# Small transposes moved from TensorE to VectorE in a fused mixture-of-experts and feed-forward kernel

## Chip, cores and metric

One core of one Trainium2 chip. The metric is the time of one execution on the device, in microseconds (us); smaller is better. Times below come from two timed runs and from one profiled execution of the kernel.

## What is computed

2048 tokens of 128 features pass through a routed mixture of 8 experts (top 2 by softmax) with a shared expert, then through a feed-forward layer with 16 blocks of 32 hidden units (top 4 blocks by a second softmax), with a residual. Cut to what matters:

```python
logits = (x @ wt.T + repeat(g @ wg.T)) / 2
w = softmax(logits); top2, idx = top_k(w, 2); top2 /= top2.sum()
gp, up = leaky(x @ w_gate[e]), x @ w_up[e]             # 8 experts of 64 hidden units
y = sum over the two chosen e of top2 * ((gp * up) @ w_down[e])
y = y + leaky(x @ sw_gate) * (x @ sw_up) @ sw_down     # shared expert, 128 hidden units
prob = softmax(y @ w_router + b_router); blocks = top_k(prob, 4)
h = relu(y @ w1.T + b1), kept only in the 4 chosen blocks of 32
out = x + h @ w2.T + b2
```

## The kernel before

Features lie on partitions and tokens along the rows; the host hands `x` over transposed. The tokens are cut into 4 groups of 512 (`g` or `f`), each of 4 tiles of 128. To keep precision at the one-pass matmul type (`f32r`), each operand is split into a high part, rounded by ScalarE, and a low part, the difference, made by GpSimd or VectorE; a product is three matmuls into one PSUM bank: high x high, low x high, high x low (`product`, L831 to L834).

Per group there are five hidden chunks (`c` = 0 shared, 1 to 4 two experts each): `gate` and `up` on TensorE, `gates` on ScalarE, `times_up` on VectorE. For the experts the routing weight of each hidden unit comes from a small matmul: `weight(g, c)` (L933) multiplies a 0/1 table `sel_w` with `w_row`, a tile that holds the weights with experts on partitions and tokens along the row, high part in rows 0 to 7, low part in rows 8 to 15. `times_weight` on VectorE multiplies that into `gu`; `h_high` (ScalarE) and `h_low` (GpSimd) split the result and `down` makes `y`. `y_high` and `y_low` split `y` and `router2(g)` makes the logits of the second router with tokens on partitions; its bias is added by a matmul of `ones` with `br_sb` in full `f32`, which the compiler builds as two instructions (L963). `pick(g, 0..9)` on VectorE finds the four best blocks; its last step writes `rest`, in which chosen blocks hold 2.0. Then `ffn_up`, `penalise(f, c)` (L1009, which adds a huge negative penalty to unchosen blocks and the bias `b1`), `relus`, `relu_low`, `ffn_down` and `result`.

Routing decisions are made with tokens on partitions and used with tokens along the row. So `w_tok` and `rest` have to be turned. TensorE does it: `turn_weights(g)` (L877) and `turn_penalties(f)` (L974) are four transposes of a 128x16 tile each, against an identity `ident` that is loaded by its own transfer, into 16 rows of a PSUM bank. ScalarE then copies the 16 rows to SBUF: `w_rows(g)` (L311), and `pen_rows(f)` (L346), which makes the penalty in the same instruction by a scale, a bias `pen_top` and a relu.

`route(part, 0..20)` on VectorE is the first router's decision, for group 0 (part 0) and for groups 1 to 3 together (part 1). Each engine works through a list written out by hand; all order between engines is by semaphores with constant values. SP's list issues the loads in the order x group 0, two pieces of `w_in`, x group 1, identity, `select`, x group 2, `w_down`, x group 3, `w1`, `w2`, and then waits for each result and stores it. ScalarE issues the other loads. TensorE begins with 12 idle matmuls on a cleared tile (`run_idle`, L1039).

Of the kernel before, what the change touches and what calls it, by code (L numbers as in the profile page):

```python
# [6 lines left out]
HID, NB = 512, 16  # L7
# [13 lines left out]
WT, WR, B2, WG, COND, BR, EYE, IOTA, SMALL_COLS = (sum((E, NB, 1, E, B, NB, B, E)[:i]) for i in range(9))  # L21
# [5 lines left out]
def build(nc: bass.Bass, x_t, w_in, w_down, w1_t, w2_t, small, eye, select, out):  # L27
# [4 lines left out]
    with ctx:  # L32
# [13 lines left out]
        ident = sb("ident", [128, 128])  # L46
        sel_sb = sb("sel_sb", [NB + 2, SEL_COLS])
        wt_sb, wr_sb, b2_sb = small_sb[:, WT:WR], small_sb[:, WR:B2], small_sb[:, B2:WG]
        wg_sb, cond_sb, br_sb = small_sb[:, WG:COND], small_sb[:, COND:BR], small_sb[:, BR:EYE]
# [9 lines left out]
        w_tok = sb("w_tok", [128, TILES, 2 * E], f32r)  # L59
# [3 lines left out]
        b1_hi = sb("b1_hi", [NB + 2, HID], f32r)  # L63
# [11 lines left out]
        ones = sb("ones", [128, 128])  # L75
        bdiag = sb("bdiag", [128, B, E])
        pen_top = sb("pen_top", [128, 1])
# [15 lines left out]
        y_bank, o_bank, turn_bank = bank[6], bank[7], bank[4]  # L93
# [27 lines left out]
        def pen_bank(f):  # L121
            return bank[3] if f == GROUPS - 1 else turn_bank

        def out_bank(f):
            return y_bank if f == GROUPS - 1 else o_bank

        def w_row_bank(g):
            return y_bank if g == 0 else bank[5]

        def logits(b, first_tile, tiles, n):  # L130
# [5 lines left out]
        STEPS1, STEPS2 = 18, 8  # L136
# [3 lines left out]
        small_in, eye_in, sel_in, wdn_in, w1_in, w2_in = (  # L140
            sem(n) for n in ("small_in", "eye_in", "sel_in", "wdn_in", "w1_in", "w2_in"))
# [9 lines left out]
        count_ready, w_tok_ready, w_turned, w_row_ready = (sem(n) for n in (  # L151
            "count_ready", "w_tok_ready", "w_turned", "w_row_ready"))
# [4 lines left out]
        gu_done, h_done, y_lo_ready, r_lo_ready, out_done, d2_ready, pen_ready = (sem(n) for n in (  # L157
            "gu_done", "h_done", "y_lo_ready", "r_lo_ready", "out_done", "d2_ready", "pen_ready"))
# [15 lines left out]

        block = ctx.enter_context(nc.Block())

        @block.sync
        def _(sp):
# [10 lines left out]
            sp.dma_start(ident[:, :], eye).then_inc(eye_in, 16)  # L189
# [16 lines left out]
        def _(pool):  # L206
# [23 lines left out]
            def clear():  # L230
                p.memset(ones[:, :], 1.0).then_inc(ones_ready, 1)
                p.memset(bdiag[:, :, :], 0.0).then_inc(zeros_ready, 1)
                p.memset(sel_w[:, :].bitcast(f32), 0.0).then_inc(zeros_ready, 1)
                p.memset(w_row[:, :].bitcast(f32), 0.0).then_inc(zeros_ready, 1)

            def pads():
                p.memset(pen_row[0][:, :].bitcast(f32), 1.0).then_inc(pad_ready, 1)
                p.memset(pen_row[1][:, :].bitcast(f32), 1.0).then_inc(pad_ready, 1)
                p.memset(sel_p[:, :].bitcast(f32), 0.0).then_inc(pad_ready, 1)
                p.memset(cand[:, :, NB:], -1.0).then_inc(pad_ready, 1)  # L240
                p.memset(pen_top[:, :], 2.0 ** 127).then_inc(pad_ready, 1)

            def blocks():
                pool.wait_ge(b1_hi_ready, 1)
                pool.wait_ge(pad_ready, 5)
                p.tensor_tensor(sel_p[0:NB + 2, :], sel_sb[:, SEL_P:LAST_B1], b1_hi[:, :].bitcast(f32),
                                ALU.subtract).then_inc(sel_p_ready, 1)


            clear()  # L250
            pads()
# [3 lines left out]
            win_low(4)  # L255
            x_low(1)
            x_low(2)
            x_low(3)
            later_low(0)
            h_low(0, 0)  # L260
# [3 lines left out]
            h_low(0, 4)  # L264
            later_low(1)
            blocks()
            h_low(1, 0)
            h_low(1, 1)
            h_low(1, 2)
            h_low(1, 3)  # L270
            h_low(1, 4)
            h_low(2, 0)
            later_low(2)
            h_low(2, 1)
            h_low(2, 2)
# [8 lines left out]
        def _(act):  # L284
# [22 lines left out]
            def w_rows(g):  # L307
                act.wait_ge(w_turned, g + 1)
                if g == 0:
                    act.wait_ge(zeros_ready, 3)  # L310
# [934 lines left out]
```

## Time and profile before

| | |
|---|---|
| median of 2 runs | 96.02 us (95.99 to 96.05) |
| the profiled execution, whole | 96.14 us |
| its span, first to last instruction | 94.3 us |
| granted TensorE clock over the span | 1.00 |
| instructions | 1395 |
| bytes moved by DMA | 3.90 MB |

The span is what the profile shows; the 1.84 us between it and the profiled execution's own time lie outside. Engines are named PE (TensorE matmul), PEld (TensorE weight load), DVE (VectorE), ACT (ScalarE), POOL (GpSimd) and SP. A matmul's stated duration contains its way through the array, so consecutive ones overlap: their start times give the rate. L12 is line 12 of the kernel.

### The profile page before, as it was taken

The numbers are of one execution on the slowest core, as the hardware profiler recorded it, in microseconds if no ns is written. First come the engines' busy times: TensorE is split into PE (matmuls) and PEld (weight loads), VectorE is DVE, ScalarE is ACT, GpSimd is POOL, SyncE is SP. The second block draws the span as 40 slices with busy tenths as digits, with TensorE's granted clock in tenths as the row PEclk, the third lists the DMA queues.
The fourth block names the chain that finished last, engine by engine and source line by source line (L and its number), as shares of the span: only waits on it lengthen the run. The fifth ranks groups of instructions, "written<-read, shape, count | busy, mean of one in ns | idle before, by whom it ended". The sixth has DMA issues, their size and how long they took to land.

```text
span 94.3 us, 1395 instructions
## 1 busy us (share of the span) xinstructions
PE 89.3 (95%) x430; PEld 71.4 (76%) x430; DVE 61.0 (65%) x193; ACT 47.0 (50%) x89; POOL 40.8 (43%) x43
## 2 busy tenths in 40 slices
PE   5988999999999999999999999999999999999960
PEld 4767889888868887678787888887888888877730
DVE  0067992899895989525537767576769715954860
ACT  0583996374775184591964720844442524119500
POOL 7939489578397031099980790045500000000000
PEclk9999999999999999999999999999999999999999
DMA  1999700000000000000000000000030000200023
GB/s 26 224 347 303 277 1 0 0 0 10 0 0 0 0 0 0 0 3 7 0 0 0 0 0 0 0 0 0 7 115 0 0 0 0 111 0 0 32 79 111
DMA packets 2769, 3.90 MB, mean 41 GB/s; under 512 B 441, under 2 KB 1465, under 8 KB 2763
## 3 DMA queue, kind: packets, MB, share of 16 engines
q1 hardware_dynamic: 2187, 3.39, 11.2%
q10 hardware_dynamic: 576, 0.44, 1.6%
q8 instruction: 3, 0.05, 0.2%
q14 instruction: 3, 0.02, 0.1%
HBM read 2.78 MB, written 1.05 MB: 41 GB/s over the span
## 4 chain that ended last, share of the span: by engine, by line
PE 81%; DVE 6%; DMA 5%; issue 2%; POOL 1%; ACT 1%; ACTq 0%; DVEq 0%
PE bank L832 12%; PE bank L833 12%; PE bank L834 12%; DMA small_sb<-small 5%; PE bank L950 4%; PE bank L1009 4%; PE bank L1022 4%; PE bank L1028 4%; PE bank L1023 4%; PE bank L945 4%; PE bank L944 4%; PE bank L933 3%; PE bank L845 3%; PE bank L839 3%; DVE h L565 2%
## 5 line engine op out<-in xcount | busy, mean ns | idle before, releaser
L227 POOL TENSOR_TENSOR h_lo<-h,h_hi 128x512 fp32r<-128x512 f32 x19 | 24.3, 1294 | 23.1 <-ACT h_hi L327 23.1
L318 ACT ACTIVATE act_g<-bank 128x512 f32<-128x512 f32 x20 | 11.8, 594 | 9.5 <-PE bank L834 9.5
L353 ACT ACTIVATE r_hi<-bank 128x512 fp32r<-128x512 f32 x16 | 9.2, 592 | 12.8 <-PE bank L1009 12.6
L565 DVE TENSOR_TENSOR h<-bank,gu 128x512 f32<-128x512 f32 x16 | 11.0, 686 | 5.7 <-PE bank L933 5.5
L327 ACT ACTIVATE h_hi<-h 128x512 fp32r<-128x512 f32 x20 | 12.3, 625 | 4.7 <-DVE h L565 4.7
L832 PE MATMUL bank<-x_hi,win_hi 128*128 128x512 f32 x36 | 14.6, 406 | 0.0
L833 PE MATMUL bank<-x_hi,win_lo 128*128 128x512 f32 x36 | 14.2, 395 | 0.0
L834 PE MATMUL bank<-x_lo,win_hi 128*128 128x512 f32 x36 | 14.1, 392 | 0.0
L574 DVE SCALAR_TENSOR_TENSOR r_lo<-bank,r_hi 128x512 fp32r<-128x512 f32 x16 | 10.8, 683 | 3.4 <-ACT r_hi L353 3.3
L557 DVE TENSOR_TENSOR gu<-bank,act_g 128x512 f32<-128x512 f32 x16 | 10.8, 682 | 1.4 <-PE bank L834 1.3
L832 PEld LDWEIGHTS bank<-x_hi,win_hi 128*128 128x128 f32 x36 | 6.8, 188 | 2.3 <-issue 0.9
L950 PE MATMUL bank<-h_lo,wdn_hi 128*128 128x512 f32 x20 | 8.0, 400 | 0.1
L834 PEld LDWEIGHTS bank<-x_lo,win_hi 128*128 128x128 f32 x36 | 6.8, 188 | 1.5
L945 PE MATMUL bank<-h_hi,wdn_lo 128*128 128x512 f32 x20 | 7.9, 396 | 0.0
L944 PE MATMUL bank<-h_hi,wdn_hi 128*128 128x512 f32 x20 | 7.9, 394 | 0.0
L833 PEld LDWEIGHTS bank<-x_hi,win_lo 128*128 128x128 f32 x36 | 6.8, 188 | 1.2
L933 PE MATMUL bank<-w_row,sel_w 128*128 128x512 f32 x16 | 6.5, 405 | 0.0
L1022 PE MATMUL bank<-r_hi,w_hi 128*128 128x512 f32 x16 | 6.4, 401 | 0.0
L832 PE MATMUL bank<-y_hi,w_hi 128*128 128x512 f32 x16 | 6.3, 396 | 0.0
L834 PE MATMUL bank<-y_lo,w_hi 128*128 128x512 f32 x16 | 6.3, 396 | 0.0
L1023 PE MATMUL bank<-r_hi,w_lo 128*128 128x512 f32 x16 | 6.3, 394 | 0.0
L833 PE MATMUL bank<-y_hi,w_lo 128*128 128x512 f32 x16 | 6.3, 394 | 0.0
(115 smaller groups left out, 162.9 us busy)
## 6 DMA issues: line engine op xcount, KB each, us to landing
x_raw<-x_t SPq DMA_DIRECT2D x4, 256.0 KB, 5.9
out<-x_raw SPq DMA_DIRECT2D x3, 256.0 KB, 2.1
w_raw<-w_t SPq DMA_DIRECT2D x2, 256.0 KB, 7.0
win_raw<-w_in ACTq DMA_DIRECT2D x3, 128.0 KB, 4.7
wdn_raw<-w_down SPq DMA_DIRECT2D x1, 320.0 KB, 6.5
win_raw<-w_in SPq DMA_DIRECT2D x2, 128.0 KB, 4.4
out<-x_raw SPq DMA_DIRECT2D x2, 128.0 KB, 1.9
sel_sb<-select SPq DMA_DIRECT2D x1, 108.0 KB
```

The source lines that it names most:

```text
L227: p.tensor_tensor(h_lo[g % 2][:, c, :], h[g % 2][:, c, :], h_hi[g % 2][:, c, :].bitcast(f32), ALU.subtract).then_inc(h_lo_ready, 1)
L318: a.activation(act_g[:, c, :], g_bank(g, c)[:, :], ACT.Prelu, alpha=LEAK).then_inc(gate_ready, 1)
L327: a.activation(h_hi[g % 2][:, c, :], h[g % 2][:, c, :], ACT.Copy).then_inc(h_hi_ready, 1)
L557: v.tensor_tensor(h[g % 2][:, c, :] if c == 0 else gu[g % 2][:, c - 1, :], u_bank(g, c)[:, :], act_g[:, c, :], ALU.mult).then_inc(gu_done, 1)
L565: v.tensor_tensor(h[g % 2][:, c, :], w_bank[:, :], gu[g % 2][:, c - 1, :], ALU.mult).then_inc(h_done, 1)
L574: v.scalar_tensor_tensor(r_lo[:, c, :], z_bank(f, c)[:, :], 0.0, r_hi[:, c, :].bitcast(f32), ALU.max, ALU.subtract).then_inc(r_lo_ready, 1)
L832: t_.matmul(dst, w_hi, m_hi, start=True, stop=False)
L833: t_.matmul(dst, w_lo, m_hi, start=False, stop=False)
L834: return t_.matmul(dst, w_hi, m_lo, start=False, stop=stop)
L944: t_.matmul(y_bank[:, :], wdn_hi[:, at], h_hi[g % 2][:, c, :], start=(c == 0), stop=False)
L945: t_.matmul(y_bank[:, :], wdn_lo[:, at], h_hi[g % 2][:, c, :], start=False, stop=False)
L950: last = t_.matmul(y_bank[:, :], wdn_hi[:, at], h_lo[g % 2][:, c, :], start=False, stop=(c == MC - 1))
```

## The change

- **Weights.** `w_tok` is padded to 32 columns per tile. `turn_weights(g)` moves to VectorE: one instruction turns the 32x32 squares of a 128x128 tile (four tiles of 32 columns), each within its own quadrant of 32 partitions. So the weights of tokens 0 to 31 of a tile land on partitions 0 to 31, those of tokens 32 to 63 on partitions 32 to 63, and so on. GpSimd (`spread_weights(g)`) writes them into the 512 columns of `w_row`, multiplied with a 0/1 table so that each quadrant keeps only its own 32 tokens.
- **Selections.** `sel_w` and `sel_p` hold their rows four times, once per quadrant; the `select` input has 128 rows in place of 18. The identity and its transfer go.
- **Penalties.** `pick` gets two more steps: 10 makes the penalty from `rest` (below 1.5, times -2^126) into `pen_tok`, 11 turns it on VectorE. `pen_rows(f)` is four ScalarE copies, one per quadrant. `turn_penalties` and its PSUM banks go.
- **Router bias.** VectorE splits it once into two rows (`bias`), and the matmul with `ones` is of the one-pass type.
- **Lists.** The lists of ScalarE, VectorE, GpSimd and TensorE are written anew. Group 0's first products come ahead of the first router; `ffn_up(0, 1)` and `(0, 0)` come earlier; `result(2)` comes behind the last `relu_low`; ScalarE takes `x_high(1)` and `x_high(2)` ahead of `win_high(4)` and `gates(0, 1)`. `run_idle` has 10 matmuls in place of 12.

```diff
@@ SP
             load_x(1)
-            sp.dma_start(ident[:, :], eye).then_inc(eye_in, 16)
             sp.dma_start(sel_sb[:, :], select).then_inc(sel_in, 16)
             load_x(2)
@@ GpSimd
+            def spread_weights(g):
+                pool.wait_ge(w_turned, g + 1)
...
+                turned = w_turn[:, g * TG * Q:(g + 1) * TG * Q].rearrange("p (t r) -> p t r", r=Q)
+                own = small_sb[:, QUAD:IOTA]
+                p.tensor_tensor(group(w_row, g).rearrange("p (t q r) -> p t q r", t=TG, r=Q),
+                                turned.unsqueeze(2).to_broadcast([128, TG, QUADS, Q]),
+                                own.unsqueeze(1).unsqueeze(3).to_broadcast([128, TG, QUADS, Q]),
+                                ALU.mult).then_inc(w_row_ready, 1)
...
-                p.memset(w_row[:, :].bitcast(f32), 0.0).then_inc(zeros_ready, 1)
+                p.memset(w_tok[:, :, :].bitcast(f32), 0.0).then_inc(zeros_ready, 1)
@@ the list of GpSimd
             x_low(1)
             x_low(2)
+            win_low(4)
             x_low(3)
+            h_low(0, 0)
+            spread_weights(0)
             later_low(0)
...
+            h_low(1, 0)
             later_low(1)
+            later_low(2)
+            spread_weights(1)
+            spread_weights(2)
             h_low(1, 1)
@@ ScalarE
-            def w_rows(g):
...
             def pen_rows(f):
...
-                a.activation(pen_row[f % 2][0:NB, :], pen_bank(f)[0:NB, :], ACT.Relu, scale=-(2.0 ** 126),
-                             bias=pen_top[0:NB, :]).then_inc(pen_row_ready, 1)
+                to = pen_row[f % 2].rearrange("p (t r) -> p t r", t=TG)
+                for q in range(QUADS):
+                    last = a.activation(to[quadrant(q), :, quadrant(q)],
+                                        pen_turn[f % 2][quadrant(q), :].rearrange("p (t r) -> p t r", t=TG), ACT.Copy)
+                last.then_inc(pen_row_ready, 1)
@@ the list of ScalarE
             win_high(3)
+            gates(0, 0)
+            x_high(1)
+            x_high(2)
             win_high(4)
+            gates(0, 1)
             exp1(0)
...
             relus(2, 2)
+            relus(2, 3)
             pen_rows(3)
-            relus(2, 3)
@@ VectorE
+            def turn_weights(g):
+                dve.wait_ge(w_tok_ready, 2 if g == 0 else 4)
+                v.transpose(w_turn[:, g * TG * Q:(g + 1) * TG * Q],
+                            w_tok[:, g * TG:(g + 1) * TG, :].rearrange("p t e -> p (t e)").bitcast(f32))\
+                    .then_inc(w_turned, 1)
...
+                elif n == 10:
+                    after(9)
+                    v.tensor_scalar(pen_tok[g % 2][:, :, 0:NB], rest[:, :, 0:NB], 1.5, -(2.0 ** 126),
+                                    ALU.is_lt, ALU.mult).then_inc(step2, 1)
+                elif n == 11:
+                    after(10)
+                    v.transpose(pen_turn[g % 2][:, :], pen_tok[g % 2].rearrange("p t e -> p (t e)"))\
+                        .then_inc(pen_turned, 1)
...
+            def bias():
+                dve.wait_ge(small_in, 16)
+                v.tensor_copy(br_last[:, :], small_sb[:, BR_LAST:EYE]).then_inc(br_ready, 1)
+                dve.wait_ge(br_ready, 1)
+                v.tensor_tensor(br_hl[:, :], small_sb[:, BR:BR_LAST], br_last[:, :].bitcast(f32), ALU.subtract)\
+                    .then_inc(br_ready, 1)
@@ the list of VectorE
             clear_warm()
-            routers_high()
-            router1_low()
             x0_low()
             win0_low()
             condition()
+            routers_high()
+            router1_low()
+            times_up(0, 0)
             route(0, 0)
...
+            times_up(0, 1)
             route(0, 20)
+            turn_weights(0)
             times_up(0, 2)
             route(1, 0)
             route(1, 1)
+            bias()
             route(1, 2)
             times_up(0, 3)
             route(1, 3)
+            times_weight(0, 1)
@@ TensorE
-            def turn_weights(g):
...
-            def turn_penalties(f):
...
                 t_.matmul(logits(y_bank, 0, TG, NB)[:, :, 0, :], ones[:, :],
-                          br_sb.unsqueeze(1).to_broadcast([128, TG, NB]),
+                          br_hl[:, :].unsqueeze(1).to_broadcast([128, TG, NB]),
@@ the list of TensorE (the first router and condition stood behind first_hi(0, 1))
-            run_idle(12)
+            run_idle(10)
             conditions()
+            first_hi(0, 1)
             first_hi(0, 0)
+            first_lo(0, 0)
+            first_lo(0, 1)
+            first_hi(1, 1)
+            first_hi(1, 0)
+            first_lo(1, 0)
+            gate(0, 2)
             route_group(0, 0)
             route_condition(0)
+            route_group(1, 1)
             first_lo(1, 1)
             up(0, 2)
+            gate(0, 3)
             gate(0, 4)
             route_group(1, 2)
             route_group(1, 3)
             route_condition(1)
+            up(0, 3)
+            gate(1, 0)
             weight(0, 1)
             up(0, 4)
+            gate(1, 1)
             weight(0, 2)
...
             router2(3)
+            ffn_up(2, 2)
+            ffn_up(3, 1)
             ffn_up(3, 0)
+            penalise(2, 2)
             ffn_up(2, 3)
             ffn_down(2, 0)
+            ffn_down(2, 1)
+            penalise(2, 3)
             ffn_up(3, 2)
             ffn_down(2, 2)
+            ffn_down(2, 3)
             penalise(3, 0)
```

## Rows read from the trace of the kernel before

**Rows 1.** The page's first part: busy time, share of the span, instructions.

```profile
PE 89.3 (95%) x430; PEld 71.4 (76%) x430; DVE 61.0 (65%) x193; ACT 47.0 (50%) x89; POOL 40.8 (43%) x43
```

**Rows 2.** Busy time by stretch: length, each engine's busy time, clock, DMA share, GB/s.

```profile
5.99:91.08 85.09, 84.63 (x416) 68.04 (x416) 59.58 (x188) 44.78 (x86) 36.52 (x30) 1.00 0.09 30
16.00:28.00 12.00, 11.89 (x54) 9.44 (x55) 10.50 (x28) 7.06 (x13) 8.48 (x8) 1.00 0.01 2
```

**Rows 3.** Waits of the engines: waited for; total us, times, longest.

```profile
PEld bank L950 <- POOL h_lo L227: 0.5, 1, 0.5
```

**Rows 4.** Chain of waits: start us, us, what.

```profile
13.39 0.34 PE bank L839 x4
13.73 0.44 PE bank L845 x4
...
29.06 0.44 PE bank L877 x4
...
30.29 0.27 PE bank L963 x2
...
31.92 0.24 PE bank L832
...
39.92 0.37 PE bank L832
```

**Rows 5.** Groups of instructions on TensorE: busy us, mean ns; idle before.

```profile
L877 PE MATMUL bank<-ident,w_tok 128*16 128x128 f32 x16 | 2.4, 272 | 0.0
L974 PE MATMUL bank<-ident,rest 128*16 128x128 f32 x16 | 2.4, 272 | 0.0
```

**Rows 6.** The beginning: the warm-up's weight loads (min/median/max ns), timelines of VectorE, TensorE.

```profile
L1039 PEld LDWEIGHTS bank<-warm x12: 187/330/333, 1.1 to 4.9; 128*128 128x128 f32 x12
...
6.54 0.95 DVE L658 TENSOR_TENSOR win_lo<-win_raw,win_hi 128x256 fp32r<-128x256 f32 x1
...
8.25 0.22 DVE L479 TENSOR_REDUCE l<-bank 128x32 f32<-128x64 f32 x1 [0.49 <-PE bank L866]
...
13.34 0.18 DVE L549 TENSOR_TENSOR w_tok<-bank,w_tok 128x32 fp32r<-128x32 f32 x1
...
16.66 0.36 DVE L479 TENSOR_REDUCE l<-bank 128x96 f32<-128x192 f32 x1 [1.95 <-PE bank L866]
...
5.99 0.73 PE L890 MATMUL bank<-x_hi,win_hi 128*128 128x512 f32 x2
...
7.83 0.38 PE L866 MATMUL bank<-bdiag,ones 128*128 128x32 f32 x2 [0.33 <-DVE bdiag L664]
```

**Rows 7.** Groups of instructions on VectorE, and one line of its timeline.

```profile
L557 DVE TENSOR_TENSOR gu<-bank,act_g 128x512 f32<-128x512 f32 x16 | 10.8, 682 | 1.4 <-PE bank L834 1.3
...
L593 DVE TENSOR_REDUCE l<-bank 128x64 f32<-128x128 f32 x4 | 1.2, 291 | 6.4 <-PE bank L963 6.4
...
L522 DVE TENSOR_SCALAR den<-den 128x12 f32<-128x12 f32 x1 | 1.1, 1084 | 0.0
...
L615 DVE SCALAR_TENSOR_TENSOR cand<-s 128x64 f32<-128x64 f32 x4 | 0.9, 224 | 0.1
...
L522 DVE TENSOR_SCALAR den<-den 128x4 f32<-128x4 f32 x1 | 0.2, 159 | 0.0
...
22.55 1.08 DVE L522 TENSOR_SCALAR den<-den 128x12 f32<-128x12 f32 x1
```

**Rows 8.** Groups of instructions on ScalarE.

```profile
L346 ACT ACTIVATE pen_row<-bank,pen_top 16x512 fp32r<-16x512 f32 x4 | 2.7, 675 | 5.0 <-PE bank L974 5.0
...
L337 ACT ACTIVATE e<-d 128x64 f32<-128x64 f32 x4 | 1.0, 254 | 2.4 <-DVE d L600 2.4
```

**Rows 9.** Groups of instructions on GpSimd, and one line of its timeline.

```profile
L227 POOL TENSOR_TENSOR h_lo<-h,h_hi 128x512 fp32r<-128x512 f32 x19 | 24.3, 1294 | 23.1 <-ACT h_hi L327 23.1
...
22.32 1.29 POOL L227 TENSOR_TENSOR h_lo<-h,h_hi 128x512 fp32r<-128x512 f32 x1 [0.37 <-ACT h_hi L327]
```

**Rows 10.** The page: GB/s in 40 slices, and the select table's transfer.

```profile
GB/s 26 224 347 303 277 1 0 0 0 10 0 0 0 0 0 0 0 3 7 0 0 0 0 0 0 0 0 0 7 115 0 0 0 0 111 0 0 32 79 111
...
sel_sb<-select SPq DMA_DIRECT2D x1, 108.0 KB
```

**Rows 11.** The end: timelines of VectorE, ScalarE and TensorE (start us, us).

```profile
77.43 0.29 DVE L593 TENSOR_REDUCE l<-bank 128x64 f32<-128x128 f32 x1 [2.27 <-PE bank L963]
...
83.16 0.16 DVE L630 MATCH_REPLACE8 rest<-top,cand 128x20 f32<-128x20 f32 x1
...
84.91 0.68 ACT L346 ACTIVATE pen_row<-bank,pen_top 16x512 fp32r<-16x512 f32 x1 [1.94 <-PE bank L974]
...
89.97 1.09 PE L1028 MATMUL bank<-r_lo,w_hi 128*128 128x512 f32 x4
```

More of the change, by code:

```diff
@@ L18, with build @@
 LEAK = 0.01
-WT, WR, B2, WG, COND, BR, EYE, IOTA, SMALL_COLS = (sum((E, NB, 1, E, B, NB, B, E)[:i]) for i in range(9))
+WT, WR, B2, WG, COND, BR, BR_LAST, EYE, QUAD, IOTA, SMALL_COLS = (
+    sum((E, NB, 1, E, B, NB, NB, B, 4, E)[:i]) for i in range(11))
+Q = 32
+QUADS = 128 // Q
 SEL_W, SEL_P, LAST_B1, SEL_COLS = (sum((EC * 128, HID, HID)[:i]) for i in range(4))
-def build(nc: bass.Bass, x_t, w_in, w_down, w1_t, w2_t, small, eye, select, out):
+def build(nc: bass.Bass, x_t, w_in, w_down, w1_t, w2_t, small, select, out):
     f32, f32r = mybir.dt.float32, mybir.dt.float32r
@@ L436, in _ @@
             gates(3, 3)
+            pen_rows(1)
+            h_high(3, 0)
+            relus(1, 0)
+            relus(1, 1)
+            exp2(2)
             h_high(3, 1)
@@ L823, in _ @@
             relu_low(3, 3)
+            result(2)
             last_result(0)
@@ L1137, in _ @@
+            ffn_down(0, 0)
             weight(3, 2)
-            down(2, 4)
-            penalise(0, 3)
-            ffn_up(1, 0)
             up(3, 3)
-            ffn_down(0, 0)
-            up(3, 4)
-            gate(3, 4)
-            ffn_up(2, 1)
+            ffn_up(1, 1)
             router2(2)
-            turn_penalties(1)
-            weight(3, 3)
             ffn_down(0, 1)
             penalise(1, 0)
+            penalise(1, 1)
+            weight(3, 3)
             ffn_down(0, 2)
+            up(3, 4)
@@ L1152, in _ @@
             ffn_down(0, 3)
-            ffn_up(1, 1)
-            penalise(1, 1)
-            weight(3, 4)
+            gate(3, 4)
             down(3, 0)
+            ffn_up(1, 3)
             ffn_up(1, 2)
             penalise(1, 2)
+            ffn_up(2, 1)
+            penalise(1, 3)
+            weight(3, 4)
+            ffn_down(1, 0)
+            ffn_down(1, 1)
             down(3, 1)
             down(3, 2)
+            ffn_down(1, 2)
             down(3, 3)
-            ffn_up(1, 3)
-            penalise(1, 3)
@@ L1223, with quadrants @@
     b1 = arr(L0_ffn_b1).reshape(1, HID)
+    bias = arr(L0_ffn_b_router).reshape(1, NB)
+    def quadrants(a):
+        return np.tile(rows(a, Q), (QUADS, 1))
     arrays = {
```

416 lines of the change are left out of this document (178 added, 238 removed).

## The prediction

> **What bounds the kernel now.** I read the page's busy line first: TensorE is busy in 95% of the span, VectorE in 65%, ScalarE in 50%, GpSimd in 43% [rows 1]. A busy share alone doesn't make a bound, so the next view is the table of stretches: from the first real matmul at 5.99 us [rows 6] to about the end of the last, 89.97 + 1.09 [rows 11], 85.09 us long, TensorE is busy for 84.63 us [rows 2]. The waits agree: the longest of TensorE's weight loads on a compute engine after the start come to 0.5 us in all, for `h_lo` from GpSimd [rows 3]. So nearly each microsecond that leaves TensorE's list leaves the span, as long as its inputs come that much earlier too. The second look is at who comes next. Between 16 and 28 us VectorE is busy for 10.50 of 12.00 us [rows 2]: it is the only stage with a near second. A matmul's own duration (about 0.4 us) overlaps with the next, so the price on the path is read from the chain of waits, where a 512-column matmul advances it by 0.23 to 0.24 us [rows 4].
>
> **What leaves TensorE.** The weights are turned in four groups of four transposes and so are the penalties: 16 and 16 instructions [rows 5]. On the chain four of them take 0.44 us [rows 4], so eight groups are 8 x 0.44 = 3.5 us. The router bias of the second router is two instructions per group that take 0.27 us together on the chain [rows 4], in four groups. It becomes one instruction on the one-pass type. The trace has none of 64 columns; four one-pass matmuls of 16 or 8 columns take 0.34 to 0.44 us [rows 4], so about 0.11 us each; a 512-column one is 0.24. Bounds of the saving are 4 x 0.03 and 4 x 0.18 us; I take 4 x 0.16 = 0.65 us, since 64 columns are nearer to 16 than to 512. Together 4.15 us. The selection matmuls (`weight`, `penalise`) contract over 128 rows before and after and move 512 columns: no change, whether 16 or 80 of those rows hold anything. Two idle matmuls fewer at the start cost nothing: the last of the twelve loads starts at 4.9 us [rows 6], a microsecond before the first real matmul can start on ScalarE's copies at 5.99. The warm weight loads take 330 ns at the median and 187 at the least [rows 6]: TensorE was at 1.2 GHz (a full granted clock on the page notwithstanding) until the last of the warm-up, and then at 2.4 GHz. With ten it is idle some 0.4 us longer before the work starts.
>
> **What VectorE gets.** Eight transposes of 128x128 (32x32 squares), four penalty comparisons of 128x64 and two bias instructions. No transpose stands in its rows. From below the 128x64 sum that reads 128 elements is 0.29 us, from above a 128x512 product is 0.68 us [rows 7]; I take 0.3, since the number of elements decides in these rows. The comparison is like the 128x64 instruction at 0.22 us, a bias one about 0.16 us [rows 7]. Sum: 8 x 0.3 + 4 x 0.22 + 2 x 0.16 = 3.6 us. With 61 us busy before it has room on the whole (64.6 of some 91). In the first stage it has less, below.
>
> The Trainium skill ("VectorE: DVE Perf Modes", The three transpose paths) gives 311 ns for a 128x128 bf16 transpose in 32x32 blocks on VectorE, and says that only TensorE does a full 128x128. By that figure the eight would be an estimated 2.5 us of VectorE's time in place of the 2.4 above. Nothing in this trace shows one.
>
> **What ScalarE and GpSimd get.** ScalarE loses four weight-row copies. A penalty row was one 0.68 us instruction and is now four on 32 rows and 128 columns; the smallest ScalarE instruction of the trace (64 columns) is 0.25 us [rows 8], so about 1.0 to 1.1 us per group, 0.4 more. ScalarE is half idle; this matters only where a group's penalties are late, which is the last group. GpSimd gets four spreading products of 128x512, by the row of the same size 1.29 us each [rows 9], 5.2 us more, and drops the clear of `w_row` at the start, which held nothing up. Its selection `blocks` keeps 512 columns on more rows, no dearer. Its queue matters: behind `spread_weights(1)` and `(2)` stand all the `h_low` of group 1.
>
> **The first stage, worked through.** Start: `first_lo(0, 0)` now follows two matmuls directly and needs `win_lo`, whose VectorE instruction starts at 6.54 and takes 0.95 us [rows 6]. In the new order VectorE does it some 0.25 us earlier, so it ends about 7.25 and TensorE stands idle for about 0.5 us. Before, TensorE lost about as much up to 7.83, waiting for the condition table [rows 6]. Even. From 7.25 on TensorE has 3 + 2 + 2 first products, `gate(0, 2)`, the first router part and its condition (0.79 and 0.38), and the first routing decision can begin at about 10.9 us in place of 8.25 [rows 6]. Before, its chain ended in `w_tok` at 13.52, 5.3 us after its start [rows 6]; the new list keeps one product within it, so it ends near 16.1, is turned by 16.4 and spread by GpSimd by 17.8. TensorE has 0.79 + 0.47 + 3 x 0.70 + 2 x 0.79 + 0.30 + 2 x 0.70 = 6.6 us between the condition at 10.8 and `weight(0, 1)`, which it reaches at 17.4 to 17.5: a stall of 0.35 us. Then VectorE has some 2.7 us of work (a product, three routing steps, two bias instructions, a product) before `times_weight(0, 1)` ends near 19.9, and `weight(0, 2)`, due at 19.5, waits another 0.4 us. By my addition VectorE then runs without a gap to `y_low(0)` at 29.3, and `router2(0)` is due at 29.6: no further stall, with 0.3 us in hand. I add 0.75 us in all.
>
> **Inputs.** The select table grows from 18 rows (108 KB) [rows 10] to 128 rows, 786 KB, and the 64 KB identity goes: 614 KB more stand in SP's queue ahead of `load_x(2)`, `w_down`, `load_x(3)`, `w1`, `w2`. In the loading stretch the rate is 224 to 347 GB/s by slices of 2.36 us [rows 10]. Summed up, 1.41 MB are in at 7.07 us. `x_2` is complete with 1.66 MB, so near 7.9 us before; with 2.28 MB now, at the 303 GB/s of the next slice, near 9.9, and `x_3` (2.87 MB) near 11.9. `x_high(3)` comes up at about 12.5. ScalarE's list now has `x_high(2)` ahead of `gates(0, 1)`, which `gate(0, 3)` needs at 12.8; `x_2` may land as late as 11.2 for that. I cost it at nothing; TensorE's work on group 0 hides it.
>
> **The end.** Before, from the second router's last result (77.43) to the last `match_replace` (83.3) lie 5.9 us, with the turned row written on ScalarE at 84.91 [rows 11]. This holds a result and two relu instructions; the steps alone add to about 3.4 us. Now 0.24 for the comparison, 0.35 for the transpose and 1.1 for four copies follow: 5.1 us. TensorE has nine `ffn_up` and `ffn_down` items of 3 matmuls (0.70 us each) and two `penalise` after `router2(3)`, 6.8 us, before `penalise(3, 0)`. Hidden, though ScalarE's `relus(2, 3)` stands ahead of `pen_rows(3)` and leaves about 0.2 us. `result(2)` and its 256 KB store now come just before the last halves; the store can delay their landing by a few tenths. I keep that for the range.
>
> **Sum.** Span 94.3 - 3.5 - 0.65 + 0.75 = 90.9 us. The profiled execution took 96.14, 1.84 above its span; the median is 96.02, 0.12 below it. 90.9 + 1.84 - 0.12 = 92.6 us.
>
> **Rivals.**
> - A. The order hides the two stalls, and the old wait for `h_lo` goes too: 92.6 - 0.75 - 0.25 = 91.6; with 0.51 in place of 0.44 us a group 91.2 or a little under (behind two groups the next matmul takes 0.37 in place of 0.24 us on the chain [rows 4], 0.07 for each). For it: TensorE has other work that could be in front. Against: the routing chain starts 2.6 us later.
> - B. VectorE becomes the bound from 16 to 30 us. Added there are two transposes and the bias, 0.9 us, and 0.4 us of worse gaps, with 0.3 in hand in my addition: 1.0 to 1.5 us more, 93.6 to 94.1. For it: 10.50 of 12.00 us busy. Against: VectorE's 1.95 us idle before 16.66 [rows 6] is now filled.
> - C, the one that ends on the other side: the new VectorE instructions wait for GpSimd. The add on `den` takes 159 ns on 4 elements a row, and 1084 ns on 12 beside an `h_lo` of GpSimd, with whose end it ends (22.55 + 1.08 against 22.32 + 1.29) [rows 7, 9]; that is 0.92 us for each. Slower by 2% is 97.9, 5.3 us above my number, so six of the new instructions on the path would decide it; there are 14, and GpSimd is busier than before. Six at their full price give 98.1. Against: GpSimd is idle after its last `h_low`, so the end is free of it, and only the first stage lacks room: one or two waits there give 93.5 to 94.4 (case B's upper end). The Trainium skill ("GPSIMD Engine Reference", Specifications) says that GpSimd's SBUF interfaces are shared with VectorE and contend with two-port modes and with two SBUF inputs; the trace agrees with 1084 against 159 ns, but many two-input instructions in it run at their usual price beside GpSimd.
> - D. The 614 KB do more than hide: at the lowest slice's 224 GB/s `x_2` comes at 11.0 and `x_3` at 13.6, 1.1 us after ScalarE wants it, and `route_group(1, 3)` waits for `x_lo` about 1 us: 93.6. For it: the select table's rows are now on all partitions and its transfer is the longest of all. Against: the rate was above 300 in the middle of the loading.
> - E. The shorter warm-up lets TensorE begin, or stay for some microseconds, at 1.2 GHz: seven matmuls at 0.2 us more are 1.5 us, 94.1.
>
> **How the numbers follow.** Forecast 0.45 (92.0 to 93.2), A 0.20, B 0.20, C 0.05, D 0.05, E 0.05. The range from 91.2 (all of A) to 94.4 (B with one wait of C) leaves out less than 2 in 10. Faster by over 2% means below 94.1; 2% is about what a measurement of this kernel can tell from no change. Below it lie the forecast, A, most of B and D and half of E: 0.87. Within 2%: the rest of B, D, E and part of C, 0.09. Slower: C, 0.04.
>
> **What would show it.** TensorE busy near 80.5 us between its first and last real matmul, no gap over 0.5 us after 8 us except at `weight(0, 1)` and `weight(0, 2)`; a transpose on VectorE at 0.3 us and none at 1 us on the path; `w_row` of group 0 near 17.8; the last `pen_row` before TensorE asks. I am wrong if VectorE is over 90% busy from 16 to 30 with TensorE below 95% there (B), if transposes stand at 1 us (C), if ScalarE waits for `x_raw` past 11 us (D), or if matmuls after 6 us are 0.43 us apart (E).

## The result and the profile after

| | before | after |
|---|---|---|
| median of all executions | 96.07 us (10 executions) | 93.1 us (11 executions, 91.76 to 93.62) |
| profiled execution, whole | 96.14 us | 92.12 us |
| span | 94.3 us | 90.3 us |

The ratio is 0.961 with a 95% interval of 0.9554 to 0.9666: faster, by a little under 4%. The forecast was 92.6 us, a ratio of 0.964. The executions of both kernels fall into two groups, 95.9 to 96.1 (six) and 97.6 to 98.1 (four) before, 91.8 to 92.1 (five) and 93.1 to 93.6 (six) after, so that the median before lies in the lower group and the median after at the edge of the upper one, and between the lower groups the gain is 4.1 us.

The page of the profile after, part 1 as in [rows 1], and its DMA rate as in [rows 10]:

```profile
PE 85.0 (94%) x392; PEld 68.7 (76%) x392; DVE 64.3 (71%) x207; ACT 47.3 (52%) x97; POOL 43.0 (48%) x48
...
GB/s 19 209 367 410 405 94 0 0 0 7 4 0 0 0 0 0 0 0 4 0 0 7 0 0 0 0 0 0 4 0 116 7 0 116 0 0 0 0 81 152
```

Stretches of the run after, as [rows 2] (length, busy times of TensorE, its loads, VectorE, ScalarE, GpSimd, clock, DMA share, GB/s):

```profile
6.37:87.06 80.69, 80.18 (x382) 65.41 (x380) 62.59 (x204) 44.69 (x94) 40.59 (x34) 1.00 0.09 35
16.00:28.00 12.00, 11.49 (x50) 8.67 (x49) 11.22 (x34) 7.03 (x14) 7.95 (x7) 1.00 0.01 2
```

From its first to its last real matmul TensorE was busy for 84.63 of 85.09 us before [rows 2], and for 80.18 of 80.69 us now. That stretch is 4.40 us shorter; it begins 0.38 us later, the part behind it is 3.2 us in both, and so the span falls by 4.0 us. In the stage from 16 to 28 us TensorE gave up 0.4 us (11.49 against 11.89) and VectorE rose from 10.50 to 11.22: the near second came nearer.

The chain of waits after, against [rows 4] (start us, us, what):

```profile
30.70 0.35 PE bank L886 x4
31.05 0.44 PE bank L891 x4
31.49 0.13 PE bank L998
```

No transposes stand in it, and the router bias (L998) takes 0.13 us in place of 0.27. The groups on the other engines, against [rows 7 to 9] (busy us, mean ns):

```profile
L535 DVE TENSOR_SCALAR den<-den 128x4 f32<-128x4 f32 x1 | 1.2, 1233 | 0.0
L569 DVE STREAM_TRANSPOSE w_turn<-w_tok 128x128 f32<-128x128 f32 x4 | 1.2, 307 | 0.1
L658 DVE STREAM_TRANSPOSE pen_turn<-pen_tok 128x128 f32<-128x128 f32 x4 | 1.2, 306 | 0.1
...
L654 DVE TENSOR_SCALAR pen_tok<-rest 128x64 f32<-128x64 f32 x4 | 0.7, 187 | 0.0
L535 DVE TENSOR_SCALAR den<-den 128x12 f32<-128x12 f32 x1 | 0.7, 744 | 0.0
```

```profile
L363 ACT ACTIVATE pen_row<-pen_turn 32x128 fp32r<-32x128 f32 x16 | 4.9, 306 | 1.8 <-DVE pen_turn L658 1.7
```

```profile
L249 POOL TENSOR_TENSOR w_row<-w_turn,small_sb 128x512 fp32r<-128x512 f32 x4 | 4.3, 1064 | 2.3 <-DVE w_turn L569 2.3
```

The VectorE transpose takes 0.307 us (0.3 was taken), the comparison 0.187 (0.22), the spread on GpSimd 1.06 (1.29), and four penalty copies are 1.25 us from first to last (1.0 to 1.1). The prices were sound to 0.25 us. But the small add on `den` takes 1.23 us on 4 elements a row, against 0.159 in [rows 7].

### The profile page after: what moved, and what is told of

It is laid out like the page before. It is cut to its first block, busy times and chain, and to the rows that moved or that the text cites. A ratio compares the mean times of both kernels' runs of the same rounds, so it can differ in the third digit from the quotient of the medians.

```text
span 90.3 us, 1336 instructions
## 1 busy us (share of the span) xinstructions
PE 85.0 (94%) x392; PEld 68.7 (76%) x392; DVE 64.3 (71%) x207; ACT 47.3 (52%) x97; POOL 43.0 (48%) x48
## 4 chain that ended last, share of the span: by engine, by line
PE 83%; DVE 7%; DMA 6%; issue 1%; ACTq 0%; DVEq 0%
PE bank L880 13%; PE bank L882 13%; PE bank L881 12%; DMA small_sb<-small 6%; PE bank L984 5%; PE bank L978 5%; PE bank L979 5%; PE bank L968 4%; PE bank L1027 4%; PE bank L1040 4%; PE bank L1046 4%; PE bank L1041 4%; PE bank L891 2%; PE bank L886 2%; DVE den L535 1%; PE bank L925 1%
```

## The experiments

Fastest executions of the kernel before agree between the four groups of runs (95.99, 96.12, 96.01, 95.85), and those of the changed kernel too (91.76, 91.93), so where an interval is missing or too wide for a difference under 1 us, fastest executions are compared and this is said.

**One transpose in place of four (kernel before).** What a group of transposes costs.

```diff
-                for t in range(TG):
+                for t in range(1):
                     last = t_.transpose(w_row_bank(g)[0:2 * E, ...
-                for t in range(TG):
+                for t in range(1):
                     last = t_.transpose(pen_bank(f)[0:NB, ...
```

> The kernel before with one transpose in place of four in each of the eight groups on TensorE; ScalarE copies only the 128 columns that are turned, so the tokens of the other three tiles of each group go without expert weights and without their penalties. Theory 1 (TensorE's queue is the bound, each transpose costs 0.11 us of it): 24 x 0.11 = 2.6 us less, about 93.4 us. Rival (the groups stood in the shade of VectorE's or GpSimd's work in part): less than 1.5 us gained, 94.5 or more.

Measured: 95.32 us median, ratio 0.9823 (0.9777 to 0.9868); the profiled execution took 94.25. By the ratio that is 1.7 us, between the two expectations. The waits and the end of TensorE's work in this run:

```profile
PE bank L832 <- ACT act_g L318: 0.6, 1, 0.6
```

```profile
88.06 1.09 PE L1028 MATMUL bank<-r_lo,w_hi 128*128 128x512 f32 x4
```

TensorE ends at 89.15 in place of 91.06 [rows 11], 1.9 us earlier, and 0.6 us have turned into a wait for ScalarE (`act_g`, before `gate(2, 4)`) that the transposes had covered. 1.9 + 0.6 = 2.5 us for 24 transposes is 0.104 us each: the price of [rows 4] (0.44 for four) is right. The run also shows that in the old list a part of it doesn't come out. One transpose per group is still there, so what the group costs the matmul behind it isn't in this price.

**The bias in two passes again (changed kernel).**

```diff
-        br_last, br_hl = sb("br_last", [128, NB], f32r), sb("br_hl", [128, NB], f32r)
+        br_last, br_hl = sb("br_last", [128, NB]), sb("br_hl", [128, NB])
-... logits(y_bank, 0, TG, NB)[:, :, 0, :], ones[:, :],
+... logits(y_bank, 0, TG, NB)[:, :, 0, :], ones[:, :].bitcast(f32),
```

> The changed kernel with the router bias matmul on full f32 again (two instructions per group), everything else the same. Theory 1: 4 x (0.25 - 0.11) = 0.6 us more than the changed kernel (about 92.5 against 91.9). Rival (these matmuls are short and lie in a gap): no difference.

Measured: 93.04 us median, ratio 0.9657 (0.9584 to 0.973); fastest 92.48, against 91.76 to 91.93: 0.55 to 0.7 us, as theory 1 says. The ratio alone would not show it.

**The old lists with the new mechanism.** The same transposes, spreads and penalties as the changed kernel, in the lists of the kernel before.

```diff
@@ the list of GpSimd: that of before, with
             later_low(0)
             h_low(0, 0)
+            spread_weights(0)
...
             blocks()
+            spread_weights(1)
+            spread_weights(2)
@@ the list of VectorE: that of before, with
             route(0, 20)
+            turn_weights(0)
...
             route(1, 20)
+            turn_weights(1)
+            turn_weights(2)
+            bias()
...
             pick(g, 9)
+            pick(g, 10)
+            pick(g, 11)
@@ the lists of ScalarE and TensorE: those of before without w_rows and turn_*
```

> The changed kernel's transposes, spreads, penalties and bias, but in the four lists of the kernel before: each turn and spread stands directly behind what it needs, nothing else is moved. Theory 1 (what left TensorE is what was gained, the lists only keep it full): 92.0 to 93.0 us. Rival (the new lists carry the gain, or without them VectorE's and GpSimd's new work lands on the path): 94 us or more.

Measured: 103.27 us median, ratio 1.073 (1.0632 to 1.0828): slower than before by 7%, and theory 1 is wrong here. TensorE's wait, GpSimd's timeline in front of it, and the granted clock by stretches (the last three numbers: clock, DMA share, GB/s):

```profile
PE bank L968 <- POOL w_row L249: 2.6, 1, 2.6
```

```profile
14.02 1.30 POOL L218 TENSOR_TENSOR x_lo<-x_raw,x_hi 128x512 fp32r<-128x512 f32 x1 [0.33 <-ACT x_hi L315]
15.28 1.56 POOL L229 TENSOR_TENSOR wdn_lo<-wdn_raw,wdn_hi 128x640 fp32r<-128x640 f32 x1
16.78 1.28 POOL L234 TENSOR_TENSOR h_lo<-h,h_hi 128x512 fp32r<-128x512 f32 x1
18.00 1.07 POOL L249 TENSOR_TENSOR w_row<-w_turn,small_sb 128x512 fp32r<-128x512 f32 x1
```

```profile
16.00:17.00 1.00, 0.53 (x5) 0.36 (x4) 0.40 (x2) 0.00 (x0) 1.00 (x2) 1.00 0.00 0
...
18.00:19.00 1.00, 0.00 (x0) 0.00 (x0) 0.00 (x0) 0.00 (x0) 1.00 (x2) 0.50 0.00 0
...
22.00:23.00 1.00, 1.00 (x4) 0.81 (x3) 0.49 (x1) 0.00 (x0) 0.66 (x1) 0.50 0.00 0
...
24.00:25.00 1.00, 1.00 (x6) 0.82 (x5) 0.78 (x2) 0.06 (x1) 0.00 (x0) 0.95 0.00 0
```

GpSimd does `x_low(3)`, `later_low(0)` and `h_low(0, 0)` first; `w_row` is ready at 19.07, and TensorE has waited 2.6 us. While it waited the granted clock fell to 0.50, which is 1.2 GHz, and it stayed there with TensorE fully busy until about 24 us: matmuls 0.43 us apart in place of 0.23. From 19.1 to 24 that is some 11 matmuls at 0.2 us more, 2.2 us lost behind a wait of 2.6. The same run has a second such place: TensorE waits 1.65 us for `y_lo` before `router2(0)`, until 35.70, and the granted clock is at 0.50 from 37.7 to 41.2 us.

**The spreads ahead in GpSimd's list.** One cause of the last run by itself.

```diff
+            spread_weights(0)
             later_low(0)
             h_low(0, 0)
-            spread_weights(0)
...
+            spread_weights(1)
+            spread_weights(2)
             later_low(1)
             blocks()
-            spread_weights(1)
-            spread_weights(2)
```

> The run with the old lists, but GpSimd spreads the weights of group 0 ahead of later_low(0) and h_low(0, 0), and those of groups 1 and 2 ahead of later_low(1) and blocks. In the old lists TensorE waited 2.59 us for w_row at 16.5 to 19.1 us, its clock fell to half from 17.4 to 24 us, and the time was 102.3 us. Theory (the new work's place in one queue made the wait, and the wait the slow clock): 2.6 us of wait and about 3.4 us of slow clock go: 95.5 to 97 us. Rival (the old lists are unfit throughout, or the clock falls for another reason): 99 us or more.

Measured: 96.49 us median, fastest 95.01, against 102.31 with the spreads behind: 7.3 us from the places of three instructions in one queue, so the theory holds, and the fastest is 0.5 us below its range. The other three executions took 96.48 to 96.77 us with a mean clock of 0.98, the profiled one (96.50) among them. Its waits:

```profile
PE bank L886 <- DVE y_lo L590: 0.9, 1, 0.9
PEld bank L1027 <- ACT pen_row L363: 0.8, 2, 0.5
...
PE bank L880 <- ACT act_g L334: 0.8, 1, 0.8
...
PEld bank L984 <- POOL h_lo L234: 0.6, 1, 0.6
```

So the change splits up, by the fastest executions, of which this run has one: the mechanism, placed so in the old lists, gives 1.0 us of the 4.1 (96.0 to 95.0), and the new lists give the other 3.1 (95.0 to 91.9). The waits above, 0.9 + 0.8 + 0.8 + 0.6 = 3.1 us, are what the new lists had to fill; that they gained it there, wait by wait, is argued from this sum and not tested. Another placing in the old lists might give more than 1.0 us.

**Each VectorE transpose twice.** Whether VectorE's work as such costs time.

```diff
+                v.transpose(spare[:, :], w_tok[:, g * TG:(g + 1) * TG, :] ...)
                 v.transpose(w_turn[:, g * TG * Q:(g + 1) * TG * Q], ...
+                    v.transpose(spare[:, :], pen_tok[g % 2] ...)
                     v.transpose(pen_turn[g % 2][:, :], ...
```

> The changed kernel with each of the eight VectorE transposes issued twice (the first into an unused tile): 8 x 0.25 = 2 us more work on VectorE, 0.25 us of it on the last group's chain and 0.25 ahead of the first weights. Theory 1 (VectorE has room): at most 0.5 us more than the changed kernel, from those two places. Rival B (VectorE sets the pace in the first stage and where penalties are made): 1 us or more.

Measured: 92.88 us median, ratio 0.9634 (0.9561 to 0.9706); fastest 92.14, 0.2 to 0.4 us above the changed kernel. Theory 1 holds: 2 us more of VectorE cost about 0.3 us, so VectorE's sum of work does not set the pace, and rival B is out in that sense.

**`den` in PSUM.** The VectorE instruction that stretched most.

```diff
-        den = sb("den", [128, TILES])
+        at_den = at_thin + 4 * TILES + E
+        den = o_bank[:, at_den:at_den + TILES]
```

> The changed kernel with the small tile den of the first router in PSUM in place of SBUF. In the changed kernel the add on den took 1233 and 744 ns beside GpSimd, 159 alone. Theory (VectorE instructions that read only SBUF wait for GpSimd, and that delay carries TensorE's 0.51 us wait before up(0, 3)): the add falls to about 0.16 us, the wait goes, 0.3 to 0.6 us faster than the changed kernel. Rival (the delay is the instruction's own or is hidden): no difference in time.

The place in the changed kernel (timelines of VectorE, GpSimd and TensorE), and then the same instruction with `den` in PSUM:

```profile
13.18 1.23 DVE L535 TENSOR_SCALAR den<-den 128x4 f32<-128x4 f32 x1
...
15.80 0.68 DVE L578 TENSOR_TENSOR gu<-bank,act_g 128x512 f32<-128x512 f32 x1
```

```profile
13.07 1.31 POOL L218 TENSOR_TENSOR x_lo<-x_raw,x_hi 128x512 fp32r<-128x512 f32 x1
```

```profile
15.68 0.44 PE L912 MATMUL bank<-bdiag,ones 128*128 128x96 f32 x2
16.63 0.47 PE L880 MATMUL bank<-x_hi,win_hi 128*128 128x512 f32 x1 [0.51 <-DVE gu L578]
```

```profile
L536 DVE TENSOR_SCALAR bank<-bank 128x12 f32<-128x12 f32 x1 | 0.2, 170 | 0.0
...
L536 DVE TENSOR_SCALAR bank<-bank 128x4 f32<-128x4 f32 x1 | 0.2, 151 | 0.0
```

Measured: 90.92 us median, all four executions from 90.87 to 91.00, 0.9 to 1.0 us under the changed kernel's fastest (91.76 and 91.93); more than expected. The add ends with GpSimd's `x_low(3)` (13.18 + 1.23 = 14.41 against 13.07 + 1.31 = 14.38), all of `route(0)` behind it is late, and so is `times_up(0, 1)` at 15.80, for which TensorE waits 0.5 us before `up(0, 3)`, from 16.12 to 16.63. With both operands in PSUM the add takes 0.15 and 0.17 us beside the same GpSimd work, and TensorE starts `up(0, 3)` at 15.58 without a wait. The expectation missed what lies behind that wait: `w_row` also comes earlier, and the 0.3 us lost around `weight(0, 1)` and `weight(0, 2)` go too. That the operands in SBUF make the add wait is thus shown.

That it waits for GpSimd is read from the common ends. In the 14 profiles of this case 18 such adds on `den` in SBUF began while a GpSimd instruction ran, and each ended 0.02 to 0.03 us after it. A product of two SBUF tiles does the same, a VectorE transpose does not:

```profile
64.84 0.79 DVE L631 TENSOR_TENSOR s<-e,rz 128x64 f32<-128x64 f32 x1
...
64.26 1.29 POOL L234 TENSOR_TENSOR h_lo<-h,h_hi 128x512 fp32r<-128x512 f32 x1 [1.28 <-ACT h_hi L343]
```

```profile
30.93 0.31 DVE L569 STREAM_TRANSPOSE w_turn<-w_tok 128x128 f32<-128x128 f32 x1
...
29.08 2.55 POOL L229 TENSOR_TENSOR w_lo<-w_raw,w_hi 128x512 fp32r<-128x512 f32 x2
```

The product `s` takes 0.79 us beside GpSimd and 0.225 alone. The transpose takes 0.31 us in the middle of GpSimd's work, as in all 24 of its starts beside GpSimd (0.27 to 0.31). The 512-column products such as `gu`, which read one operand from PSUM, take 0.65 to 0.69 us in all 119 starts beside GpSimd. The Trainium skill ("VectorE: DVE Perf Modes", Why PSUM operands drop a tier) says that a PSUM operand keeps an instruction out of the modes that use both SBUF read ports; the trace agrees in that this instruction no longer waits, and on so few elements the slower mode costs nothing (0.15 us against 0.159 in [rows 7]).

**The same in the kernel before.**

```diff
-        den = sb("den", [128, TILES])
+        at_den = at_thin + 4 * TILES + E
+        den = o_bank[:, at_den:at_den + TILES]
```

> The kernel before with den in PSUM. There the add on den took 1084 ns in the first router's second part, and the chain of waits ran through VectorE from 19 to 24 us with a wait of TensorE of 0.27 us at its end. Theory: 0.3 us faster (95.7), and fewer executions near 97.9. Rival (the gain of 1 us belongs to the changed kernel's tighter lists): the same time.

Measured: fastest 95.72 against 96.01, 0.3 us, from one execution; the median of four, 97.35, says nothing of so small a difference. No gain near 1 us is seen here; in the changed kernel the add lies ahead of `up(0, 3)`. Three of the four executions have a mean clock of 0.96 to 0.98, so that part of the theory is not borne out. The profiled one shows where the clock fell (TensorE's matmuls; then, as above, a stretch with its clock):

```profile
15.85 0.67 PE L846 MATMUL bank<-wt_hl,x_lo 128*128 128x8 f32 x4
16.39 0.72 PE L867 MATMUL bank<-bdiag,ones 128*128 128x96 f32 x2
...
17.39 0.63 PE L833 MATMUL bank<-x_hi,win_hi 128*128 128x512 f32 x1
```

```profile
16.00:17.00 1.00, 1.00 (x7) 1.00 (x8) 0.00 (x0) 0.00 (x0) 1.00 (x2) 0.61 0.00 0
```

It fell at 16.2 us, in the first router's matmuls of 8 and 16 columns, and stayed at 0.50 until 19.6. TensorE had not waited at all there: it is busy for the whole of each microsecond from 13 to 20 us.

**The small table first.**

```diff
+                act.dma_start(small_sb[:, :], small).then_inc(small_in, 16)
                 load_w(0)
-                act.dma_start(small_sb[:, :], small).then_inc(small_in, 16)
```

> The changed kernel with ScalarE's load of the small table ahead of its first piece of w_in. In the changed kernel the first matmul after the warm-up waits for that table until 6.2 us, 0.4 us later than before. Theory (the table's landing sets the start): the start moves to about 6.0 us, 0.2 to 0.4 us faster. Rival (the first piece of w_in, now later, takes its place): same time or slower.

```profile
5.61 0.22 PE L1062 MATMUL bank<-small_sb 128*16 128x8 f32 x2
6.57 0.50 PE L925 MATMUL bank<-x_hi,win_hi 128*128 128x512 f32 x1 [0.73 <-ACT win_hi L319]
```

Measured: 92.18 us median (92.12 to 92.25), no gain: the condition matmul starts at 5.61, and the first real one then waits 0.73 us for `win_hi`, until 6.57. The rival holds: the first piece of `w_in`, now behind the table on the same queue, takes its place.

**Twelve idle matmuls, and the spread of the executions.** `run_idle(12)` in the changed kernel (twice), the changed kernel again, and `den` in PSUM with twelve. Beside the kernel before, 5 of the first 12 executions of the changed kernel (the eleven of the median and one of 91.85) took 93.1 to 93.5 us with a mean clock of 0.981, and one took 93.62 with 1.00.

```diff
-            run_idle(10)
+            run_idle(12)
```

> The changed kernel with 12 idle matmuls in place of 10. Theory (the warm-up ends before the inputs are there and the clock has risen by then): same time within 0.2 us. Rival E (the shorter warm-up costs time at 1.2 GHz in some executions): the time is lower, or the executions near 93.2 us vanish and all lie near 91.9.

> The changed kernel once more, beside the others. Theory: 91.9 us in most executions and 93.0 to 93.7 in some. Rival: as before, but only on some chips.

> The changed kernel with den in PSUM and 12 idle matmuls. Theory: den in PSUM takes away the 0.5 us wait near 16.5 us and with it the executions in which the clock falls to half from 17.8 to 20.5 us; twelve idle matmuls take away those in which the first matmuls run at 1.2 GHz. All executions within 0.3 us of 90.9. Rival (the executions near 93 us have causes outside the kernel): some of them are 1 us or more above the others here too.

> The changed kernel with 12 idle matmuls once more, as the changed kernel itself showed two kinds of late executions in six: 93.1 to 93.4 us with a mean clock of 0.981, and 93.6 us with a clock of 1.00 on record. Theory: the second kind is a start at 1.2 GHz after ten idle matmuls and is gone with twelve; the first kind belongs to the wait near 16.5 us and is still seen. Rival: both kinds are still seen (the number of idle matmuls has nothing to do with it), or neither (both came from the start).

| run | executions | us |
|---|---|---|
| twelve idle matmuls | 4 | 91.85 to 92.19 |
| the changed kernel again | 6 | 91.93; 93.09 to 93.43 four times, mean clock 0.981; 93.62, clock 1.00 |
| `den` in PSUM, twelve | 6 | 90.87 to 91.45; ratio to before 0.9495 (0.9472 to 0.9518) |
| twelve idle matmuls again | 6 | 91.88, 91.90, 92.00; 93.23, 93.29, 93.33, mean clock 0.981 |

The first run with twelve came out as its theory said, and as its rival did, since all four lie near 91.9. The changed kernel again was near 91.9 in one of six, where most were expected. `den` in PSUM with twelve missed its expectation of 0.3 us around 90.9: three of six are at 91.4, and why is open; none is 1 us or more above the others. In the last run the executions near 93.2 are back, as its theory said.

The profiled execution of the changed kernel again is one of the four (93.21 us). Its clock by stretches, and its matmuls:

```profile
16.00:17.00 1.00, 0.83 (x5) 0.63 (x5) 0.96 (x4) 0.00 (x0) 0.14 (x1) 1.00 0.00 0
...
18.00:19.00 1.00, 1.00 (x4) 0.73 (x3) 0.97 (x4) 0.26 (x1) 0.00 (x0) 0.50 0.00 0
...
20.00:21.00 1.00, 1.00 (x4) 0.77 (x4) 0.58 (x2) 0.00 (x0) 0.95 (x1) 0.66 0.00 0
21.00:22.00 1.00, 1.00 (x6) 0.83 (x5) 0.31 (x2) 0.68 (x2) 0.61 (x1) 1.00 0.00 0
```

```profile
16.49 0.47 PE L880 MATMUL bank<-x_hi,win_hi 128*128 128x512 f32 x1 [0.17 <-DVE gu L578]
...
18.08 0.63 PE L882 MATMUL bank<-x_lo,win_hi 128*128 128x512 f32 x1
18.50 0.63 PE L968 MATMUL bank<-w_row,sel_w 128*128 128x512 f32 x1
```

At 17.3 us the clock falls to 0.50 and stays there until 20.7: eight matmuls 0.43 us apart in place of 0.23 are some 1.6 us. This execution is 1.1 us longer than the profiled one above (93.21 against 92.12), which had waited longer before `up(0, 3)`. TensorE had waited 0.17 us before `up(0, 3)` in this execution; in the profiled changed kernel it waited 0.51 us there, in that with twelve idle matmuls 0.5, and in the one with the small table first 0.34, and the clock did not fall. So the length of that wait does not decide it, and the kernel before with `den` in PSUM shows a fall without any. That a wait brings the fall is not shown. The six falls in these profiles have in common that the routers' narrow matmuls (8 to 32 columns) were running or had ended less than 2 us before, but the executions without a fall have them too.

With twelve idle matmuls the fall is still there (three of six). With `den` in PSUM it was not seen in ten executions of the changed kernel, but only six of these ran beside the changed kernel, which had it in four of six. The other four ran beside the runs with twelve idle matmuls and with the small table first, which had none in eight either, with `den` in SBUF. It is not new either: 24 of the 49 executions of the kernel before took 97.5 us or more, and the 20 of them with a clock on record have a mean of 0.96 to 0.98.

The other kind has a mean clock of 1.00 and a slow start; the profiled execution of the run with the transposes twice (93.76 us) is one:

```profile
6.23 1.22 PE L929 MATMUL bank<-x_hi,win_hi 128*128 128x512 f32 x2
...
7.68 0.63 PE L940 MATMUL bank<-x_hi,win_lo 128*128 128x512 f32 x1
...
9.82 0.57 PE L935 MATMUL bank<-x_lo,win_hi 128*128 128x512 f32 x1
...
10.45 0.39 PE L884 MATMUL bank<-x_hi,win_hi 128*128 128x512 f32 x1
```

Its first real matmuls are 0.43 us apart, which is 1.2 GHz, up to about 10.2 us, though ten idle ones ran before them. The mean of 1.00 does not deny it: the trace's list of granted clocks begins at 10.19 us in this execution and at 5.56 in the profiled changed kernel, and a stretch before the first entry is shown as 1.00. In the first profiles of the kernel before and of the changed kernel the real matmuls were 0.23 us apart from the start. None of the 16 executions with twelve idle matmuls (six of them with `den` in PSUM) has the time of a late start with a mean clock of 1.00, and two of 18 of the changed kernel with ten do; that is too few to say that the two idle matmuls decide it, and it stays open. Also open is why the clock falls in some executions and not in others.

## Why the prediction came out right, point by point

- **The number.** 93.1 lies near the forecast of 92.6 partly by luck. The sum has no term for the clock, and six of the eleven executions behind the median have a mean clock of 0.981 or the time of a slow start; one more execution on record, of 91.85 us, would make the median 92.6. The others took 91.8 to 92.1 us and the span was 90.3, 0.6 us under the forecast's 90.9; that is nearer to rival A (91.6) than to the forecast. One part of A came: TensorE's wait for `h_lo`, which the sum left at nothing, is gone. It was worth 0.27 us (0.50 from L945 to L950 in place of 0.23, in the kernel before):

```profile
25.98 0.40 PE L945 MATMUL bank<-h_hi,wdn_lo 128*128 128x512 f32 x1
26.48 0.50 PE L950 MATMUL bank<-h_lo,wdn_hi 128*128 128x512 f32 x1
```

The terms as measured, 3.3 for the transposes, 0.56 for the bias, 0.27 for this wait, less 0.84 of new stalls, give 3.3 us, and the span fell by 4.0. Of the 0.7 left over a part is A's dearer matmul behind a group of transposes: 18 of the 512-column matmuls took over 0.25 us to the next start before, 13 do now. The rest is not tied to a place.
- **TensorE is the bound.** Right: 99% busy between its first and last real matmul before and after, and the span fell with its list.
- **3.5 us for the transposes.** Right: 0.104 us each by the run with a quarter of them, against the 0.11 of the sum.
- **0.65 us for the bias.** Nearly: 0.13 for 0.27 on the chain is 0.56 us, and undoing it costs 0.55 to 0.7. A one-pass matmul of 64 columns costs as much as one of 16.
- **Prices on VectorE, ScalarE, GpSimd.** Right within 0.25 us each (0.307, 0.187, 1.25, 1.06). The 311 ns of the Trainium skill ("VectorE: DVE Perf Modes", The three transpose paths) for a transpose in bf16 agree with the 307 ns measured here in f32.
- **0.75 us of stalls in the first stage.** The sum was about right (0.51 at one place and some 0.3 around two others, 0.8 in all) and its places were not. I had TensorE waiting for `w_row` before `weight(0, 1)` and `weight(0, 2)`, 0.35 and 0.4 us. It hardly waited there (gaps of 0.1 to 0.2 us more than the work needs at each), and waited 0.5 us ahead of them, before `up(0, 3)` (15.68 + 0.44 = 16.12 to 16.63), for a VectorE product behind the stretched add. The step that failed is "the new list keeps one product within it, so it ends near 16.1": the chain ended at 16.58 and `w_row` at 18.07 in place of 17.8, as the add took 1.23 us in it. That is one wait of rival C. I had given C's waits to the new instructions only, while the one that fell on the path was an old one, moved beside `x_low(3)` by starting the router 2.4 us later; in the kernel before it was over at 10.59, before GpSimd began at 10.76. The 5.3 us of the old chain held such a wait already, and I had not seen it: `wr_hl`, two SBUF tiles of 16 columns, took 1.11 us, until 13.42, beside a GpSimd product that ended at 13.39.
- **The start is "even".** It was, within 0.1 us, but not by the two stalls named. TensorE did not wait for `win_lo`, which VectorE made in 0.42 us in place of 0.95. It began 0.38 us later instead, at 6.37 in place of 5.99, as the small table landed 5.0 us after its issue in place of 4.5; and the 0.33 us of idle before the condition's matmul [rows 6] went.
- **Inputs hidden.** Right. ScalarE waited 1.70 us for `x_2`, until 10.41 (9.9 was taken), and TensorE did not wait for what hangs on it. The rate was up to 410 GB/s, above the 303 I had taken. The select table is 768 KB in the page, not 786.
- **The end hidden by 0.2 us.** Right: `pen_rows(3)` runs from 81.12 to 82.37 behind `relus(2, 3)`, and TensorE goes on to `penalise(3, 0)` at 82.52 without a gap. The late store of `result(2)` cost nothing, 3.2 us behind the last matmul as before.
- **Slower side.** C as priced, six waits, did not come. The transposes, eight of its 14 instructions, did not wait in any of their 24 starts beside GpSimd. And the argument I set against it was misread: the two-input instructions at their usual price have one operand in PSUM, and those with both in SBUF did wait (`s` 0.79 against 0.225 us, `wr_hl` 1.11 against 0.17). But the change could have been slower by another way that stood nowhere in the prediction: "as long as its inputs come that much earlier too" was a condition that I took as met by the lists. With the old lists it is not: 103.3 us, or 95.0 with the spreads well placed.
- **E, the clock.** I gave it 0.05 and only for the start. It fell in many executions, at a place I had not named, near 17 us; with the slow start of one execution this makes the median 93.1 and not 91.9. The rows of before come from an execution in which it did not fall, while 4 of 10 executions of that kernel took 97.6 us or more.

## What to carry to other kernels

When work is taken from a saturated engine, what it gives is what the others can deliver earlier: here 1.0 of 4.1 us in the old lists as I placed it, and a loss when one new instruction stood behind two long ones in GpSimd's queue. Look for small VectorE adds and products with only SBUF operands that stand on a chain beside GpSimd work; a tile of 16 columns moved to PSUM was worth 0.9 to 1.0 us here and gives, with twelve idle matmuls, 91.2 us, 5% under the kernel before. Read the granted clock and the spacing of the matmuls stage by stage, and in more than one execution: a fall cost 1 to 2 us here, and neither of the first two profiles had one.

## What the hardware showed that I had not expected

- The granted clock fell to 0.50 in the middle of the kernel, with matmuls before and behind, and stayed there for 3.4 to 6.8 us: in a wait of 2.6 us, 0.8 us behind one of 0.17, and once at 16.2 us without any wait before it. Other executions had a wait of 0.5 us and no fall.
- A start at 1.2 GHz in one profiled execution, after ten idle matmuls. The mean clock says 1.00 there, because the trace's list of clocks begins only at 10.19 us; the spacing of the matmuls (0.43 against 0.23 us) shows it.
- An add of 4 elements a row took 1.23 us, to within 0.03 us of the end of a GpSimd product; on PSUM it took 0.15 us. Small products of two SBUF tiles waited in the same way (`s` 0.79 against 0.225 us). Instructions with one operand in PSUM (`gu`, 0.65 to 0.69 us) and VectorE transposes (0.27 to 0.31 us) did not.
